# Units 0 and 1 of a fused attention and feed-forward kernel in an instruction order of their own

### What does this kernel compute?

```python
def layernorm(x): return (x - x.mean(-1)) / sqrt(x.var(-1) + 1e-5)

def attn(x):                      # x: 8 x 256 x 512, 32 query heads, 8 key/value heads, D = 128
    q, k, v = split(x @ w_qkv)    # w_qkv: 512 x 6144
    s = einsum('bqhgd,bkhd->bhgqk', q, k) * 128 ** -0.5
    s = s - slopes * sqrt(i - j)  # causal: -inf where j > i
    return einsum('bhgqk,bkhd->bqhgd', softmax(s), v) @ w_o   # w_o: 4096 x 512

def ffn(x):                       # weight 512 x 512, 64 centroids
    hits = softmax(x @ centroids.T / 0.1) > 0.01
    row_sel = any(hits, axis=0)[assignments]
    return where(any(hits, axis=1)[:, None] & row_sel[None, :], x @ weight.T + bias, 0)

x = x + attn(layernorm(x))
x = x + ffn(layernorm(x))
```

### What does the change do?

On each engine unit 1 gets a function of its own, `second_unit`, instead of the shared body, and unit 0 takes over some of its work:

- ScalarE: the root of layer norm 2 goes ahead of the exponentials of unit 0; the high copies of projections 1 and 2 of unit 1 and of layer norm tiles 0 and 1 go between the softmax parts of unit 0.
- VectorE: the scale of layer norm 2 and its four normalised tiles are made in unit 0, as are the low parts of projections 1 and 2 of unit 1 and of tiles 0 and 1. The normalised tiles go to a buffer `early_x` of their own, that overlays the not yet used oT buffers.
- TensorE: the transposes of layer norm 2 go behind projections 0 and 3 of unit 1; chunk 0 is applied behind projection 4, chunks 1 and 2 behind projection 5; output projections 0 and 1 follow at once, ahead of chunks 3 and 4 and of the scores.
- GpSimd: the sum of the first turned scores goes ahead of the split of the third slice of w_o.

```diff
--- before.py
+++ after.py
@@ -92,6 +92,9 @@
         ring_whole = sb("ring_whole", [P, RING, 512], F32, whole)
         whole.close()
         ring = sb("ring", [P, RING, 512], F32R, att)
+        early = ExitStack()
+        early_x = sb("early_x", [P, TPQ, HID], F32, early)
+        early.close()
         oT_hi = sb("oT_hi", [P, 3, 512], F32R, att)
         oT_lo = sb("oT_lo", [P, 3, 512], F32R, att)
         bias = sb("bias", [P, HPG, SEQ], F32, att)
@@ -274,6 +277,8 @@
             if own_banks(L):
                 return {0: (SC[0], SC[1], PV[0], PV[1]), 1: (SC[0], SC[1], PV[0], PV[1]),
                         6: (TR[0], TR[1], PV[0], PV[1]), 7: (TR[0], PJ[1], PV[0], PV[1])}[L][j]
+            if stats_by_act(L):
+                return (SC[1], TR[0], SC[1], TR[0])[j]
             return (SC[0], SC[1], TR[0], SC[0])[j]
 
         LAST_LOGITS = TR[0]
@@ -386,6 +391,8 @@
 
         def ln_tile(L, j):
 
+            if stats_by_act(L):
+                return early_x[:, j, :]
             if j < PROB_TILES:
                 return prob[:, j, :]
             if isinstance(L, int) and L == 0:
@@ -720,7 +727,6 @@
             for h in range(HPG):
                 if h == 2:
                     v_lo_part(0)
-                if h == 3:
                     sum_scores(0, 0)
                 split_o(0, h)
             pool.wait_ge(raw_split, 2 * NC)
@@ -881,14 +887,11 @@
             def body(u, proj, attn, L=None, quad=None, p=None, lag=2):
 
                 if attn:
-                    if is_second(u):
-                        pT_hi_part(u, 0)
                     exps(u - 1, 3)
                     exps(u - 1, 4)
-                    if not is_second(u):
-                        pT_hi_part(u, 0)
+                    pT_hi_part(u, 0)
                 for i in range(PROJ_OUTS + lag - 2):
-                    if proj and i < PROJ_OUTS - 1 and not (i == 0 and is_second(u)):
+                    if proj and i < PROJ_OUTS - 1:
                         proj_hi(u, i)
                         if is_first(u) and i == 1:
                             ln_sums(2)
@@ -921,6 +924,8 @@
                     act.wait_ge(v_lo_done, u + 1)
                     copy_logits(p)
                     cluster_exps(p)
+                if is_first(u):
+                    ln_root(2)
                 exps(u, 0)
                 exps(u, 1)
                 if is_first(u):
@@ -928,6 +933,38 @@
                 normalise(u, 0)
                 if is_first(u):
                     proj_hi(u + 1, 0)
+                    ln_hi(2, 0, 2)
+                    ln_hi(2, 1, 2)
+                    proj_hi(u + 1, 1)
+                exps(u, 2)
+                if is_first(u):
+                    proj_hi(u + 1, 2)
+                normalise(u, 1)
+
+            def second_unit(u):
+                pT_hi_part(u, 0)
+                exps(u - 1, 3)
+                exps(u - 1, 4)
+                normalise(u - 1, 2)
+                pT_hi_part(u, 1)
+                exps(u - 1, 5)
+                pT_hi_part(u, 2)
+                proj_hi(u, 3)
+                oT_hi_part(u, 0)
+                normalise(u - 1, 3)
+                oT_hi_part(u, 1)
+                proj_hi(u, 4)
+                pT_hi_part(u, 3)
+                ln_hi(2, 2, 2)
+                ln_hi(2, 3, 2)
+                pT_hi_part(u, 4)
+                pT_hi_part(u, 5)
+                oT_hi_part(u, 2)
+                oT_hi_part(u, 3)
+                v_hi_part(u)
+                exps(u, 0)
+                exps(u, 1)
+                normalise(u, 0)
                 exps(u, 2)
                 normalise(u, 1)
 
@@ -947,8 +984,8 @@
             ln_hi(0, 3, 0)
             first_w_hi(3)
             body(0, True, False, 1, 1)
-            for u in range(1, QUADS - 1):
-                body(u, True, True, u + 1, u + 1, lag=3 if u == 1 else 2)
+            second_unit(1)
+            body(2, True, True, 3, 3)
             with act.Fori(QUADS - 1, UNITS - 2) as u:
                 body(u, True, True)
 
@@ -1050,7 +1087,7 @@
                     dve.wait_ge(p_turned, u * CHUNKS - 1)
                 if not (isinstance(L, int) and L == 0):
                     dve.wait_ge(ln_mm, L * TPQ - TPQ + j + 1)
-                    if j >= PROB_TILES and not (isinstance(L, int) and L >= 6):
+                    if j >= PROB_TILES and not stats_by_act(L) and not (isinstance(L, int) and L >= 6):
                         dve.wait_ge(ln_mm, L * TPQ + 1)
                 if stats_by_act(L):
                     dve.tensor_scalar(ln_tile(L, j), acc[:, rows(quad, j, 1)], negmean[:, j:j + 1], rs[:, 5, j:j + 1],
@@ -1223,10 +1260,12 @@
                         invert_sums(u - 1, 2)
                     if attn and i == 1:
                         find_max(u - 1, 1)
-                    if proj and i < PROJ_OUTS - 1 and not (i == 0 and is_second(u)):
+                    if proj and i < PROJ_OUTS - 1:
                         proj_lo(u, i)
                     if proj and i == PROJ_OUTS - 1:
                         turn_v(u)
+                        if is_first(u):
+                            ln_var(2)
                     if attn:
                         if i == 1:
                             turn(u - 1, 3)
@@ -1264,7 +1303,12 @@
                     turn_scores(u, 0)
                     add_bias(u, 0)
                     add_bias(u, 1)
+                    dve.wait_ge(x_loaded[2], 16)
+                    ln_scale(2)
+                    ln_apply(2, 0, 2)
+                    ln_apply(2, 1, 2)
                     invert_sums(u, 0)
+                    ln_apply(2, 2, 2)
                     turn(u, 0)
                     turn(u, 1)
                     turn_scores(u, 1)
@@ -1272,8 +1316,13 @@
                     find_max(u, 0)
                     add_bias(u, 3)
                     add_bias(u, 4)
+                    proj_lo(u + 1, 1)
                     invert_sums(u, 1)
+                    ln_lo(2, 0, 2)
+                    ln_lo(2, 1, 2)
                     turn(u, 2)
+                    ln_apply(2, 3, 2)
+                    proj_lo(u + 1, 2)
                     return
                 add_out(u, 0)
                 turn_scores(u, 0)
@@ -1315,6 +1364,40 @@
                 if p == 0:
                     dense_part(p, source, 3)
 
+            def second_unit(u):
+
+                invert_sums(u - 1, 2)
+                find_max(u - 1, 1)
+                turn(u - 1, 3)
+                turn(u - 1, 4)
+                invert_sums(u - 1, 3)
+                proj_lo(u, 3)
+                oT_lo_part(u, 0)
+                turn(u - 1, 5)
+                oT_lo_part(u, 1)
+                proj_lo(u, 4)
+                turn_v(u)
+                add_out(u, 0)
+                ln_lo(2, 2, 2)
+                ln_lo(2, 3, 2)
+                add_out(u, 1)
+                turn_scores(u, 0)
+                oT_lo_part(u, 2)
+                add_bias(u, 0)
+                add_bias(u, 1)
+                oT_lo_part(u, 3)
+                invert_sums(u, 0)
+                add_out(u, 2)
+                turn_scores(u, 1)
+                turn(u, 0)
+                turn(u, 1)
+                find_max(u, 0)
+                add_out(u, 3)
+                add_bias(u, 3)
+                add_bias(u, 4)
+                invert_sums(u, 1)
+                turn(u, 2)
+
             dve.sem_inc(dense_out, TPQ)
             for j in range(TPQ):
                 dve.wait_ge(tile_loaded[j], 16)
@@ -1337,10 +1420,9 @@
             dve.tensor_scalar(dist[:], bias[:, 3, :], -0.5, None, ALU.mult).then_inc(dist_ready, 1)
             dve.wait_ge(x_loaded[1], 16)
             body(0, True, False, 1, 1, 1)
-            dve.wait_ge(x_loaded[2], 16)
             dve.wait_ge(x_loaded[3], 16)
-            for u in range(1, QUADS - 1):
-                body(u, True, True, u + 1, u + 1, u + 1, lag=3 if u == 1 else 2)
+            second_unit(1)
+            body(2, True, True, 3, 3, 3)
             with dve.Fori(QUADS - 1, UNITS - 2) as u:
                 body(u, True, True)
 
@@ -1467,7 +1549,12 @@
 
             def ln_transpose(L, j):
                 pe.wait_ge(ln_ready, L * TPQ + j + 1)
-                if not own_banks(L) and j == TPQ - 1:
+                if stats_by_act(L):
+                    if j == 0:
+                        pe.wait_ge(scores_biased, 2)
+                    elif j >= 2:
+                        pe.wait_ge(ln_lo_done, L * TPQ + j - 1)
+                elif not own_banks(L) and j == TPQ - 1:
                     pe.wait_ge(ln_lo_done, L * TPQ + 1)
                 for c in range(NC):
                     ins = pe.transpose(ps[:, ln_bank(L, j), c * P:(c + 1) * P], ln_tile(L, j)[:, c * P:(c + 1) * P], ident[:])
@@ -1640,12 +1727,6 @@
                             pe.wait_ge(wT_lo_done, NC + 1)
                             pe.wait_ge(cl_exp_done, p + 1)
                             pe.wait_ge(dense_out, p * TPQ + TPQ)
-                        if is_second(u):
-                            if i == 1:
```

(53 more changed lines are left out.)

### Where does the old version spend its time?

The page is one execution under the profiler, slowest core; times in us unless marked ns, Lnnn a source line. Parts: engine busy times, 40 slices in busy tenths (PEclk is TensorE's granted clock), DMA queues, the critical chain, the costliest instruction groups (busy, mean ns, idle before and its releaser), DMA issues.

```text
span 1251.4 us, 20683 instructions
## 1 busy us (share of the span) xinstructions
PE 1229.4 (98%) x5880; PEld 1030.7 (82%) x5880; DVE 712.9 (57%) x1638; ACT 753.8 (60%) x2171; POOL 578.8 (46%) x512
## 2 busy tenths in 40 slices
PE   8899999999999999999999999999999999999998
PEld 7688888888888888888888888888888888888877
DVE  7567545555555555555555555555545555567677
ACT  4866565666555656665556566655565666556543
POOL 3532646326453556336463465436463364334223
PEclk9899999999999999999999999999999999999999
DMA  6543445444553444434444454444454454623203
GB/s 202 164 140 125 148 149 173 146 134 151 159 166 119 159 160 151 159 126 159 153 155 137 143 176 151 151 134 158 140 171 142 134 173 135 195 85 116 78 27 135
DMA packets 209563, 180.72 MB, mean 144 GB/s; under 512 B 12096, under 2 KB 162368, under 8 KB 209536
## 3 DMA queue, kind: packets, MB, share of 16 engines
q1 hardware_dynamic: 205504, 167.55, 40.9%
q0 software_dynamic: 4032, 12.85, 3.4%
HBM read 101.45 MB, written 78.91 MB: 144 GB/s over the span
## 4 chain that ended last, share of the span: by engine, by line
PE 81%; issue 6%; POOL 5%; ACT 3%; DVE 2%; DMA 2%; POOLq 0%; SPq 0%; DVEq 0%
PE ps L1453 79%; POOL wo_lo L586 2%; POOL ring L627 1%; POOL vT L635 1%; PE ps L1473 1%; POOL wo_hi L584 1%; DMA prob<-turned_s 0%; ACT prob L827 0%; PE ps L1483 0%; PE ps L1577 0%; DMA acc<-in_L_attn_hidden_states 0%; POOL raw L595 0%; DMA vT<-turned_s 0%; ACT vT L827 0%; ACT prob L840 0%
## 5 line engine op out<-in xcount | busy, mean ns | idle before, releaser
L1453 PE MATMUL ps<-xnT,wqkv_hi 128*128 (+2 forms) x1560 | 481.6, 390 | 3.3 <-DVE qT_lo L1074 3.3
L627 POOL TENSOR_TENSOR ring<-ring_whole,pT_hi 128x512 fp32r<-128x512 f32 x189 | 244.3, 1295 | 396.8 <-ACT pT_hi L818 395.4
L1453 PEld LDWEIGHTS ps<-xnT,wqkv_hi 128*128 128x128 f32 x1560 | 291.1, 189 | 62.2 <-DVE qT_lo L1074 3.7
L1453 PE MATMUL ps<-xnT,wqkv_lo 128*128 (+1 forms) x780 | 303.6, 389 | 0.0
L827 ACT ACTIVATE prob<-prob,negmax 128x256 f32<-128x256 f32 (+1 forms) x384 | 176.7, 462 | 155.9 <-DVE negmax L1151 125.2
L1453 PE MATMUL ps<-wo_hi,oT_hi 128*128 128x512 f32 x512 | 199.9, 391 | 0.0
L1453 PE MATMUL ps<-wo_lo,oT_hi 128*128 128x512 f32 x512 | 199.6, 390 | 0.0
L1453 PE MATMUL ps<-wo_hi,oT_lo 128*128 128x512 f32 x512 | 199.2, 389 | 0.0
L818 ACT ACTIVATE pT_hi<-ring_whole 128x512 fp32r<-128x512 f32 x189 | 117.9, 624 | 116.4 <-DMA ring_whole<-turned 62.7
L1128 DVE TENSOR_TENSOR acc<-ps,acc 128x512 f32 (+1 forms) x128 | 88.4, 690 | 156.9 <-PE ps L1453 156.9
L840 ACT ACTIVATE prob<-prob,rinv 128x256 f32<-128x256 f32 (+1 forms) x384 | 150.1, 463 | 38.7 <-DVE rinv L1157 38.7
(11 more groups left out here) (157 smaller groups left out, 1742.6 us busy)
## 6 DMA issues: line engine op xcount, KB each, us to landing
turned<-ring_whole SPq DMA_DIRECT2D x189, 256.0 KB, 2.1
ring_whole<-turned SPq DMA_DIRECT2D x189, 256.0 KB, 2.9
turned_v<-vT SPq DMA_DIRECT2D x32, 256.0 KB, 2.0
turned_s<-prob SPq DMA_DIRECT2D x32, 256.0 KB, 2.0
prob<-turned_s SPq DMA_DIRECT2D x32, 256.0 KB, 2.8
turned_s<-vT SPq DMA_DIRECT2D x32, 256.0 KB, 2.0
vT<-turned_s SPq DMA_DIRECT2D x32, 256.0 KB, 3.9
vT<-turned_v SPq DMA_DIRECT2D x31, 256.0 KB, 2.7
```

What stands on the lines that cost most here:

```text
L627: pool.tensor_tensor(ring_slot(c), whole_slot(c), pT_hi[:, c % 2, :].bitcast(F32), ALU.subtract).then_inc(pT_lo_done, 1)
L1453: ins = pe.matmul(dst, l, r, start=start and m == 0, stop=stop and m == n - 1)
```

### What were the times without the change?

| | |
|---|---|
| time, median of 3 | 1250.92 us (1250.74 to 1251.03) |
| the profiled execution, own time | 1253.09 us |
| its span in the profile | 1251.4 us |
| PE (TensorE matmul) busy | 1229.4 us, 98% |
| VectorE (DVE) busy | 712.9 us, 57% |
| ScalarE (ACT) busy | 753.8 us, 60% |
| GpSimd (POOL) busy | 578.8 us, 46% |
| chain that ended last | PE 81%, issue 6%, POOL 5%, ACT 3%, DVE 2%, DMA 2% |

### Faster or slower?

The edit hardly moved the run time (-0.48%).

| | before | after |
|---|---|---|
| time, median | 1251.03 us (7 runs, 1249.84 to 1253.48) | 1245.73 us (7 runs, 1244.83 to 1246.29) |
| ratio | | 0.9952, 95% interval 0.9942 to 0.9962 |
| span of the profiled execution | 1251.4 us | 1243.2 us |
| mean granted clock in it | 0.997 | 1.000 |
| waits of TensorE in unit 1, as its timeline marks them | 5.11 us | 1.67 us |

The kernel got faster by 0.48%. First, the timeline of TensorE after: start, duration, instruction, and in brackets the idle time before it and what ended it. The first and last rows are the first projections of units 1 and 2; the others answer to the earlier trace rows.

The account below looks back on a forecast made before the run. TensorE (98% busy) was taken as the bound; 1.57 + 3.27 + 2.52 = 7.4 us of gain, less 1.2 us of new waits, left 6.2 us: 1244.7 us, range 1242.8 to 1248.0.

Parts of the forecast that it names:

- The two long waits: TensorE in unit 1: idle 1.57 us for chunk 0's low part and 3.27 us for a query projection's, both expected to go.
- The slow projection: Unit 1, projection after the 3.27 us wait: 5.29 us instead of 2.77 at a fallen clock; 2.52 us to gain.
- New short waits: Unit 1, at the last normalised tile and output projections 0 and 1: about 1.2 us in all, taken off the gain.
- The tile's part: Unit 1, layer norm transposes: the last normalised tile comes just when wanted; part of about 1.2 us of short waits.
- The gain stays: Start of unit 2: it begins with the same work behind it, so the gain of 6.2 us should stay.
- The forecast of 6.2 us: Whole kernel: gain of 7.4 us less 1.2 us of new short waits, giving 1244.7 us.
- Every part of the change bears on the path: Units 0 and 1: all the moves were said to bear on the path, with the work itself unchanged.
- The later applications: Unit 1: fifth projection and layer norm transposes ahead of the first application, about 2.77 plus 1.7 us over the 1.57 us wait.
- The sum of the scores ahead of the split of w_o: Unit 1: the sum of the turned scores no longer waits behind that split, 0.77 us and its load.
- The strongest way to end slower: Work pushed into unit 0 delays its softmax; output projections wait several us, clock falls longer: 1254 us; chance of slower 0.04.

### Why was the prediction right, and where it was off?

The main cause: TensorE sets the end of this kernel, and in unit 1 it stood idle for 5.11 us for want of results that ScalarE had queued behind the softmax of unit 0; the idle time brought the granted clock down from 1.00 to 0.50, from 2.4 to 1.2 GHz, which cost about 2.4 us more. The change has the high and low copies of two projections and the layer norm's tiles made earlier, and puts transposes, a projection and two output projections where TensorE would wait for turned probabilities, so 3.44 us of idle time and all of the slow stretch go: unit 1 takes 39.91 us instead of 45.74, the kernel 1245.73 instead of 1251.03.

- **The two long waits, 1.57 us for the low part of chunk 0 and 3.27 us for that of a query, go.** Right: no wait of unit 1 is longer than 0.84 us after the change. And for the reason given: chunk 0 is not ready earlier (12.91 us into unit 1 instead of 12.38), TensorE has other work until then.
- **The slow projection, 2.52 us over its usual time, was counted as part of the gain.** Right, and shown by itself: with the copies of two projections put back into unit 1, one wait of 3.16 us came back and the kernel took 1252.31 us; with 28 transposes that nobody needs laid into that wait, 1249.61 us, 2.6 us less by the ratios to the kernel before, at a mean clock of 0.9998 instead of 0.9971. Without this term the sum would have been 1.57 + 3.27 - 1.2 = 3.6 us, well short of the measured 5.3. The Trainium skill, page "TensorE: Matmul & The Clock Gate", section "HAM oscillation — how this bites in real kernels", describes the same in a matmul loop: work behind a wait for data starts at half rate, and that penalty comes on top of the wait. The traces here agree, with 5.29 and 4.44 us for a projection that takes 2.77 us otherwise; only, in the second case its first two matmuls still ran at full rate.
- **New short waits of about 1.2 us in all, for the last normalised tile and ahead of the output projections.** The places were right, the size was off: 0.84 + 0.83 = 1.67 us. The tile's part was put down to a close arrival. It is rather that VectorE took 1.49 us for this tile instead of 0.52 to 0.55 for the other three, while GpSimd was busy beside it (below).
- **The gain stays, as unit 2 begins with the same work behind it.** Right: unit 2 took 38.84 us before and after. The forecast of 6.2 us stands against 5.83 in unit 1 and 5.3 between the medians.
- **Every part of the change bears on the path.** Wrong in part. The later applications were counted as cover for the wait for chunk 0. With them put back, one projection earlier, the kernel took 1245.74 us, the same, as the transposes of the layer norm and the wait for their last tile already reach past the point where the low part of chunk 0 is ready. The sum of the scores ahead of the split of w_o was not tried by itself, so its share is open; in the traces that sum ends 6.30 us into unit 1 instead of 6.58.
- **What the prediction doesn't say is that the waits stand behind one another.** It adds them up as separate items. The copies of two projections moved up alone gave nothing (1253.0 us, ratio 1.0006 [0.9996, 1.0015]): the 3.27 us wait became one of 3.72 us at the layer norm's transposes, whose root ScalarE made only at 55.36, behind the softmax and a table load of 1.28 us. With these copies alone put back in the changed kernel, the gain was gone (1252.31 us), and so it was with two output projections alone put back (1253.48 us; a wait of 4.00 us for chunk 3, and one of 1.35 us behind it). In these three runs one wait of 3.16 to 4.00 us was left or uncovered, and it cost the gain in full, the slow clock with it. The sum was right only since the change was made as a whole.
- **The strongest way to end slower**, a delayed softmax of unit 0 and a wait of several us ahead of the output projections, did not come: that wait is 0.83 us, and chunk 0, the first result of that softmax, came 0.5 us later into unit 1 than before.

### What carries over to other kernels?

Where one engine is busy all the time except in one stretch, list every result that it will want there and when each is ready, not just the waits that the profile shows: a wait that is taken away can uncover the next one, and moving one part alone may show nothing. Price an idle stretch at its length plus the slow projection behind it, read from the rows of the same trace; short waits (0.84, 0.83 us here) cost only their length. A result that can't come earlier may be met by work put ahead of it. Filling a wait that can't be removed with unneeded work can give back the clock's part (2.6 us here), but only if no further wait follows closely: in the kernel before it gave nothing.

### What did the runs show of the hardware?

**A VectorE instruction that lasts as long as one of GpSimd beside it.** The timeline of all engines in the kernel after:

```profile
46.89 1.27 POOL L634 TENSOR_TENSOR ring<-ring_whole,pT_hi 128x512 fp32r<-128x512 f32 x1 [1.39 <-ACT pT_hi L824]
46.96 1.49 DVE L1093 TENSOR_SCALAR early_x<-acc,negmean,rs 128x512 f32<-128x512 f32 x1
```

VectorE starts the fourth tile 0.07 us behind GpSimd's subtraction and ends it 0.29 us behind that one's end; it takes 1.49 us instead of 0.52 to 0.55 for the three tiles that it began while GpSimd stood idle. The same came back in the traces of four other variants (1.49 to 1.51 us, each beside a subtraction of 1.28 to 1.30 us that had begun 0.07 us earlier). The Trainium skill, page "SBUF — State Buffer", section "Who interferes with whom", states that a tensor_scalar of VectorE can enter a mode in which it shares a pair of ports with GpSimd, and that the engine which issues second is then blocked for the whole instruction of the first. These times agree with it; that the instruction ran in such a mode no row here shows. The tile's delay accounts for the 0.84 us wait of TensorE: at 0.55 us the tile would have been ready at 47.51, before TensorE had made the transposes ahead of it (47.66); that another place for it would save this time was not tried.

**The clock fell after a sum of shorter waits, too.** It fell at waits of 3.16, 3.72 and 4.00 us, and also, in the kernel before with its idle time filled, behind 1.88 us and 0.70 us with only four transposes between them; it stayed up behind single waits of 0.84, 1.26 and 1.57 us. At the waits of 3.72 and 4.00 us it was down when TensorE went on. At that of 3.16 us, in the kernel after with the copies put back, the first two matmuls took 0.57 us, at full rate, before matmuls of 512 columns came 0.43 us apart instead of 0.23. How long the slow stretch lasts varies from run to run: the mean clock of the kernel before lay between 0.995 and 0.999 in 31 runs, and its times scattered over 4.1 us, while the three kernels without a long idle stretch scattered over 1.1 to 2.0 us at 0.999 to 1.000.
